# A four-stage transformer kernel: operations called in a new order on every engine, smaller first gate batches, and the head rsqrt moved from GpSimd to VectorE

## The edit

Every operation becomes a function of one group, and the step of each engine calls these functions in a new order. The skews are finer: a group's attention runs at step i-19 and the last addition of stage d at i-30, eleven steps apart where it was five; the fronts follow a list (FRONT). The gate chains take 2, 2, 4, 4 and 4 groups instead of 4, 4, 4 and 4, and each is called in five pieces among other work of VectorE. The sync engine issues all loads of x and context ahead of the gate DMAs, and all stores last. TensorE's waits for a bank to be read out are kept for each bank.

Some work moves. The head 1/sqrt leaves GpSimd for eight small VectorE operations (an integer seed and two refinements). The clamp and the rounding step of stage b leave VectorE for GpSimd, with an absolute value on ScalarE in place of the exponent mask. The division of the window weights moves behind the product: one VectorE operation less on 128x256, and the addition of stage c in four parts. One GpSimd operation of the window (off) goes, and the distance is used for both.

```diff
+    FRONT = [0, 0, 1, 2, 3, 3, 4, 4, 5, 6, 7, 8, 9, 10, 11, 12]
+    CHAIN = [1, 3, 5, 9, 13]
+    CHAIN_GROUPS = [[0, 1], [2, 3], [4, 5, 6, 7], [8, 9, 10, 11], [12, 13, 14, 15]]
+    STEPS = 126
+    CHAIN_OF = [c for c, groups in enumerate(CHAIN_GROUPS) for _ in groups]
+    QUAD_OF = [slice(32 * n, 32 * n + 32) for groups in CHAIN_GROUPS for n in range(len(groups))]
+    ROWS_OF = [slice(0, 32 * len(groups)) for groups in CHAIN_GROUPS]
...
-                    pool.tensor_tensor(h_rstd[:, 0:8], h_var[:, 0:8], half_power[:, 0:8], ALU.pow).then_inc(h_rstd_ready, 1)
-                    pool.wait_ge(h_var_ready, g + 1)
-                    if started(g):
-                        pool.wait_ge(h_n_ready, g)
-                    pool.tensor_tensor(h_rstd[:, 8:16], h_var[:, 8:16], half_power[:, 8:16], ALU.pow).then_inc(h_rstd_ready, 1)
...
+            def b_clamp(g):
+
+                pool.wait_ge(normed_ready[B_], TPG * g + TPG)
+                if started(g):
+                    pool.wait_ge(x_q_ready, g)
+                pool.tensor_scalar(clipped[:, :], normed[B_][:, :, :].rearrange("p j d -> p (j d)"), FP8_MAX, -FP8_MAX, ALU.min, ALU.max)\
+                    .then_inc(clipped_ready, 1)
+
+            def b_magic(g):
+
+                pool.wait_ge(b_abs_ready, g + 1)
+                if started(g):
+                    pool.wait_ge(x_q_ready, g)
+                pool.tensor_scalar(magic[:, :], b_abs_x[:, :], FP8_MAX * ROUND_E4M3, 1.5 * E4M3_MIN_NORMAL * ROUND_E4M3, ALU.min, ALU.max)\
...
+                if works(i, 30):
+                    d_add(i - 30)
+                if works(i, 24):
+                    b_magic(i - 24)
+                if works(i, 24):
+                    b_shifted(i - 24)
+                if works(i, 22):
+                    a_add(i - 22)
+                if works(i, 25):
+                    c_rstd(i - 25)
+                for g in fronts(i, 17):
+                    a_rstd(g)
+                if i == 17:
                     make_constants()
...
+                if works(i, 29):
+                    d_square(i - 29)
+                if works(i, 27):
+                    c_weigh(i - 27)
+                if works(i, 28):
+                    d_rstd(i - 28)
+                if works(i, 23):
+                    b_clamp(i - 23)
+                if works(i, 26):
+                    c_dist(i - 26)
+                if works(i, 20):
+                    v_center(i - 20)
+                if works(i, 22):
+                    b_rstd(i - 22)
+                if works(i, 21):
+                    h_scale(i - 21)
...
+            def b_abs(g):
+
+                act.wait_ge(normed_ready[B_], TPG * g + TPG)
+                if started(g):
+                    act.wait_ge(magic_ready, g)
+                act.activation(b_abs_x[:, :], normed[B_][:, :, :].rearrange("p j d -> p (j d)"), ACT.Abs, scale=ROUND_E4M3).then_inc(b_abs_ready, 1)
...
+            def h_newton(g):
+
+                dve.wait_ge(h_var_ready, g + 1)
+                dve.tensor_scalar(h_seed[:, :].bitcast(I32), h_var[:, :].bitcast(I32), -0.5, RSQRT_SEED, ALU.mult, ALU.add)\
+                    .then_inc(newton_step, 1)
+                dve.wait_ge(newton_step, 8 * g + 1)
+                dve.tensor_tensor(h_square[:, :], h_seed[:, :], h_seed[:, :], ALU.mult).then_inc(newton_step, 1)
+                dve.wait_ge(newton_step, 8 * g + 2)
+                dve.tensor_tensor(h_excess[:, :], h_square[:, :], h_var[:, :], ALU.mult).then_inc(newton_step, 1)
+                dve.wait_ge(newton_step, 8 * g + 3)
+                dve.scalar_tensor_tensor(out=h_bend[:, :], in0=h_excess[:, :], scalar=-10.0 / 3.0, in1=h_excess[:, :], op0=ALU.add, op1=ALU.mult)\
+                    .then_inc(newton_step, 1)
+                dve.wait_ge(newton_step, 8 * g + 4)
+                dve.scalar_tensor_tensor(out=h_near[:, :], in0=h_bend[:, :], scalar=5.0, in1=h_seed[:, :], op0=ALU.add, op1=ALU.mult)\
+                    .then_inc(newton_step, 1)
+                dve.wait_ge(newton_step, 8 * g + 5)
+                dve.tensor_tensor(h_square[:, :], h_near[:, :], h_near[:, :], ALU.mult).then_inc(newton_step, 1)
+                dve.wait_ge(newton_step, 8 * g + 6)
+                dve.scalar_tensor_tensor(out=h_slope[:, :], in0=h_square[:, :], scalar=-0.5 * NEAR * NEAR, in1=h_var[:, :], op0=ALU.mult,
+                                         op1=ALU.mult).then_inc(newton_step, 1)
+                dve.wait_ge(newton_step, 8 * g + 7)
+                if started(g):
+                    dve.wait_ge(h_n_ready, g)
+                dve.scalar_tensor_tensor(out=h_rstd[:, :], in0=h_slope[:, :], scalar=1.5, in1=h_near[:, :], op0=ALU.add, op1=ALU.mult)\
+                    .then_inc(newton_step, 1)
+
+            def h_apply(g):
+
+                dve.wait_ge(newton_step, 8 * g + 8)
+                if started(g):
+                    dve.wait_ge(h_s_ready, g)
+                dve.tensor_tensor(h_n[:, :, :].rearrange("p (k c) d -> p k c d", k=2), heads_ps[:, :, :, 0:DH],
+                                  h_rstd[:, :].rearrange("p (k c) -> p k c", k=2).unsqueeze(3).to_broadcast([P, 2, 8, DH]),
...
+            def c_add(g):
+
+                dve.wait_ge(win_in_psum, g + 1)
+                dve.wait_ge(rden_ready, g + 1)
+                for j in range(TPG):
+                    dve.scalar_tensor_tensor(out=x_all[:, g, j, :], in0=bank[5][:, P * j:P * j + P], scalar=rden[:, j:j + 1],
+                                             in1=x_all[:, g, j, :], op0=ALU.mult, op1=ALU.add).then_inc(stage_c_done, 1)
...
+                if works(i, 20):
+                    h_apply(i - 20)
+                for g in fronts(i, 16):
+                    a_shift(g)
+                if works(i, 26):
+                    c_sum(i - 26)
+                if works(i, 28):
+                    d_gate(i - 28)
+                if works(i, 25):
+                    c_edges(i - 25)
+                if works(i, 23):
+                    b_add(i - 23)
+                if works(i, 25):
+                    c_max(i - 25)
+                if works(i, 21):
+                    b_shift(i - 21)
+                for c in chains(i, 17):
+                    chain_split(c)
+                for g in fronts(i, 15):
+                    a_stats(g)
+                if i == 15:
+                    prepare_gate_weights()
+                if works(i, 23):
+                    c_stats(i - 23)
+                for c in chains(i, 16):
+                    chain_abs(c)
+                if works(i, 27):
+                    d_mix(i - 27)
...
+                for c in chains(i, 16):
+                    chain_z(c)
+                if works(i, 22):
+                    b_round(i - 22)
+                if i == 17:
                     prepare_weights()
...
+                for g in fronts(i, 17):
+                    v_mean_copy(g)
+                for c in chains(i, 16):
+                    chain_log(c)
+                if works(i, 26):
+                    c_add(i - 26)
+                if works(i, 23):
+                    c_shift(i - 23)
+                if works(i, 25):
+                    c_ends(i - 25)
+                if works(i, 20):
+                    b_stats(i - 20)
+                for c in chains(i, 16):
+                    chain_max(c)
+                if works(i, 26):
+                    d_stats(i - 26)
+                if works(i, 19):
+                    h_norm(i - 19)
+                if works(i, 19):
+                    h_spread(i - 19)
+                if works(i, 24):
+                    c_pos(i - 24)
+                if works(i, 26):
+                    d_shift(i - 26)
+                if works(i, 19):
+                    h_newton(i - 19)
...
-                    dve.tensor_scalar(magic[:, :].bitcast(U32), clipped[:, :].bitcast(U32), 0x7F800000, None, ALU.bitwise_and)\
-                        .then_inc(expo_ready, 1)
...
+            def store(g):
+
+                sp.wait_ge(stage_d_done, g + 1)
+                sp.dma_start(out_dram[g], x_all[:, g, :, :]).then_inc(stored, 16)
...
+                if works(i, 110):
+                    store(i - 110)
+                for c in chains(i, 29):
+                    spread_parts(c)
+                for g in fronts(i, 0):
+                    load(g)
                 if i == 0:
...
                     load_weights()
...
+                for g in fronts(i, 29):
                     spread_gates(g)
...
+
+            for i in range(STEPS):
...
+            def wait_read_out(*used):
+
+                for b in used:
+                    for semaphore, count in read_out[b]:
+                        pe.wait_ge(semaphore, count)
...
+                if works(i, 28):
+                    value(i - 28)
+                if works(i, 23):
+                    ffn(i - 23)
+                if works(i, 24):
+                    c_transposes(i - 24)
+                if i == 17:
                     transpose_weights()
-
-            steps(step)
```

(197 more changed lines are left out.)

1537 lines of the change are left out of this document (657 added, 880 removed).

## What the kernel has to compute

```python
def _L0_xattn_ref(q, k, v, igate_kernel, igate_bias, fgate_kernel, fgate_bias, outnorm_scale):
    gate_in = jnp.concatenate([q, k, v], axis=-1)
    ig = gate_in @ igate_kernel + igate_bias
    fg = gate_in @ fgate_kernel + fgate_bias
    ...
    hs = _mlstm_parallel_stabilized(qh, kh, vh, ig, fg)
    hn = _multihead_layernorm(hs, outnorm_scale)
...
def _mlstm_parallel_stabilized(q, k, v, igate_preact, fgate_preact):
    log_fg = jax.nn.log_sigmoid(fgate_preact)
    cs = cumsum of log_fg, with a zero in front
    log_D = causal(cs_i - cs_j) + igate_preact_j
    max_log_D = jnp.max(log_D, axis=-1, keepdims=True)
    D = jnp.exp(log_D - max_log_D)
    C = qk * D
    normalizer = jnp.maximum(jnp.abs(jnp.sum(C, axis=-1, keepdims=True)), jnp.exp(-max_log_D))
    C_norm = C / (normalizer + EPS_BACKEND)
    return jnp.einsum('bhst,bhtd->bhsd', C_norm, v)
...
# stage a (gated cross attention), b (fp8 linear), c (window attention), d (token-mixing FFN)
x = x + _L0_xattn_ref(_layernorm(x, axis=-1), ctx_1024, ctx_1024, ...)
x = x + _L0_ffn_ref(_layernorm(x, axis=-1), L0_ffn_weight_fp8, L0_ffn_bias, ...)   # x rounded to e4m3, linear
x = x + _L1_xattn_ref(ctx_1024, _layernorm(x, axis=-1), L1_xattn_W_a, L1_xattn_W_p, L1_xattn_V_p)
x = x + _L1_ffn_ref(_layernorm(x, axis=-1), L1_ffn_W_r, L1_ffn_W_k, L1_ffn_W_v, L1_ffn_mu_r, L1_ffn_mu_k)
```

## Baseline

| | |
|---|---|
| time, median of 3 runs | 528.65 us (528.25 to 528.85) |
| time of the profiled execution | 528.52 us |
| span of the profile | 526.8 us |
| TensorE (PE) busy | 387.4 us, 74% |
| VectorE (DVE) busy | 319.3 us, 61% |
| ScalarE (ACT) busy | 282.6 us, 54% |
| GpSimd (POOL) busy | 294.6 us, 56% |
| mean granted TensorE clock | 0.815 |
| the chain that ended last | issue 37%, POOL 21%, PE 19%, DVE 11%, ACT 7% |

### Its profile

The page is one execution under the profiler, slowest core; times in us unless marked ns, Lnnn a source line. Parts: engine busy times, 40 slices in busy tenths (PEclk is TensorE's granted clock), DMA queues, the critical chain, the costliest instruction groups (busy, mean ns, idle before and its releaser), DMA issues.

```text
span 526.8 us, 12932 instructions
## 1 busy us (share of the span) xinstructions
PE 387.4 (74%) x4436; PEld 284.8 (54%) x4454; DVE 319.3 (61%) x1185; ACT 282.6 (54%) x671; POOL 294.6 (56%) x388
## 2 busy tenths in 40 slices
PE   2237359779597979886979897868987877775655
PEld 1124136547384757654857665746665655653633
DVE  1311543346966867689649577896978868736330
ACT  2215423235356776774468776537576576565530
POOL 2363100664448576775467776667787786843321
PEclk9999655565566898897598999778999989879776
DMA  4212221110101010200100000001000000000000
GB/s 114 81 41 59 66 61 41 44 41 1 45 18 39 6 44 22 61 4 12 31 4 21 4 22 23 2 12 30 22 2 22 22 2 22 21 2 21 22 20 20
DMA packets 31779, 15.12 MB, mean 29 GB/s; under 512 B 4731, under 2 KB 31714, under 8 KB 31714
## 3 DMA queue, kind: packets, MB, share of 16 engines
q1 hardware_dynamic: 31714, 14.30, 9.7%
HBM read 8.85 MB, written 4.19 MB: 25 GB/s over the span
## 4 chain that ended last, share of the span: by engine, by line
issue 37%; POOL 21%; PE 19%; DVE 11%; ACT 7%; SPq 3%; DMA 1%; POOLq 1%; DVEq 0%; ACTq 0%
POOL h_rstd L542 3%; POOL h_s L587 2%; POOL x_all L600 2%; PE banks L1338 2%; POOL clipped L568 2%; ACT normed_b L694 2%; PE banks L1347 2%; ACT normed_c L673 2%; POOL x_all L606 2%; PE banks L1348 2%; POOL k_act L549 2%; POOL rstd_a L497 1%; POOL rstd_d L531 1%; POOL rstd_b L511 1%; PE banks L1463 1%
## 5 line engine op out<-in xcount | busy, mean ns | idle before, releaser
L538 POOL TENSOR_TENSOR h_rstd<-h_var,half_power 128x8 f32<-128x8 f32 x16 | 27.2, 1698 | 31.9 <-DVE h_var L1071 31.9
L673 ACT ACTIVATE normed_c<-x_all,shift_c,rstd_c 128x128 f32<-128x128 f32 x64 | 26.4, 483 | 19.7 <-DVE shift_c L980 19.6
L1347 PE MATMUL banks<-w_mix,x_now 128*128 128x128 f32 x128 | 31.7, 337 | 1.6 <-ACT k_relu L715 1.6
L1338 PEld LDWEIGHTS banks<-vp_col,hid 100*128 100x128 f32 x128 | 17.1, 208 | 26.8 <-ACT hid L709 26.8
L793 ACT ACTIVATE normed_a<-x_all,shift_a,rstd_a 128x128 f32<-128x128 f32 x64 | 26.2, 489 | 8.8 <-DVE shift_a L861 8.7
L1348 PE MATMUL banks<-w_mix,x_prev 128*128 128x128 f32 x128 | 30.3, 326 | 0.0
L728 ACT ACTIVATE normed_d<-x_all,shift_d,rstd_d 128x128 f32<-128x128 f32 x64 | 26.3, 482 | 5.5 <-DVE shift_d L1089 5.5
L595 POOL TENSOR_TENSOR pg<-prob,gauss 128x256 f32<-128x256 f32 x16 | 11.6, 726 | 31.4 <-DVE prob L1187 31.4
L1338 PE MATMUL banks<-vp_col,hid 100*128 100x1 f32 x128 | 18.5, 265 | 12.8 <-ACT hid L709 12.8
L765 ACT ACTIVATE prob<-scm,neg_max 128x64 f32<-128x64 f32 x64 | 17.0, 336 | 18.5 <-DVE neg_max L1158 18.5
L1347 PEld LDWEIGHTS banks<-w_mix,x_now 128*128 128x128 f32 x128 | 24.5, 239 | 4.4 <-issue 4.4
(11 more groups left out here) (206 smaller groups left out, 1243.3 us busy)
## 6 DMA issues: line engine op xcount, KB each, us to landing
x_all<-in_x_dram SPq DMA_DIRECT2D x16, 256.0 KB, 2.9
ctx_all<-in_ctx_dram SPq DMA_DIRECT2D x16, 256.0 KB, 3.3
out_dram<-x_all SPq DMA_DIRECT2D x16, 256.0 KB, 2.3
gate_rows<-gate_cols SPq DMA_DIRECT2D x128, 2.0 KB
group_parts<-parts SPq DMA_DIRECT2D x48, 20.0 KB, 1.8
w_raw<-in_L_ffn_weight_fp_dram SPq DMA_DIRECT2D x1, 64.0 KB
w_raw<-in_L_xattn_W_a_dram SPq DMA_DIRECT2D x1, 64.0 KB
w_raw<-in_L_ffn_W_r_dram SPq DMA_DIRECT2D x1, 64.0 KB
```

Of the source, the lines that this page charges most:

```text
L538: pool.tensor_tensor(h_rstd[:, 0:8], h_var[:, 0:8], half_power[:, 0:8], ALU.pow).then_inc(h_rstd_ready, 1)
L673: act.activation(normed[C_][:, j, :], x_all[:, g, j, :], ACT.Identity, bias=shift[C_][:, j:j + 1], scale=rstd[C_][:, j:j + 1]).then_inc(no ...
L1338: last = pe.matmul(z_ps[:, j:j + 1], hid[:, P * j:P * j + P], vp_col[:, :], start=True, stop=True)
L1347: pe.matmul(bank[7][:, tokens], x_now[:, tokens], w_mix[:, 0, :], start=True, stop=False)
```

## Measured

The edit saved 9.1% of the run time.

The changed kernel takes 481.43 us (median of four executions) against 528.45 us. One of the four ran in a slow state and took 634.45 us; the other three, 477.85 to 482.88 us, give the ratio 0.9088 (95% interval 0.9028 to 0.9148), so 9.1% less. The profiled execution took 477.85 us with a span of 475.7 us, 51.1 us less than the span before.

The account below looks back on a forecast made before the run. The prediction took order and dependences, carried by GpSimd's queue, to set the step, and TensorE to bound it at about 22 us after the change. Sum: 528.65 - 42 - 13 - 15 + 8 = about 467 us, range 430 to 522.

Parts of the forecast that it names:

- main mechanism: Between groups: longer skews hide most handovers and the head powers leave GpSimd's queue, shortening the step from 24.5 to 24.9 us.
- the steps and chains: Steps between groups: 16 x 2.6 = 42 us less; gate chains, split and interleaved: some 13 us back of 3 x 9.
- GpSimd's queue, with the two powers in it, carries the step: Ordinary step: no engine full; order and dependences set it, carried by GpSimd's queue with the two head powers, 3.4 us.
- The bound of the step, TensorE at about 22 us: Step between groups: with most handovers hidden, TensorE, busy 21.1 us a group, bounds it at about 22 us.
- the first attention comes some 15 us sooner: Start: the first gate chain waits for two groups instead of four, bringing the first attention forward from 91.5 us by some 15.
- The price of the deeper pipeline, 8 us: Filling and draining of the pipeline: the longer skews were estimated to add 8 us.
- The rival of the prediction: Handovers in the new order keep the step at 24.6 us, six more skew steps cost: about 555 us; slower, chance 0.13.

## Afterwards

### Why the prediction was right, and which of its terms were off

The prediction was 467 us (430 to 522) for a measured 481.4 us: faster, and inside the range. Its main mechanism, a shorter step through longer skews with the powers out of GpSimd's queue, holds. Its terms were off in both directions: the steps and chains gained 16 us more than forecast, the start 10 us less, and the end cost 16 us more. That the sum came within 15 us is in part luck.

**The main cause.** The time fell because the step from one group's head norm to the next fell from 23.6 to 18.9 us on average, 71 us over 15 steps. The new order and the powers' leaving GpSimd make that together, and neither does alone. With all the new operations in the old order the kernel took 511.8 us, 3.0% less than before. With the new order and the powers left on GpSimd it took 512.4 us, 2.6% less. Both together took 481.4 us, 9.1% less. The other moved operations were in all three, so 2 to 3% may be theirs; no run left them out of the new order. The powers' move by itself, in the kernel before, left 529.3 us against 527.0 (at best 7 us less, by one of four executions). TensorE's granted clock is not the cause: it rose from 0.815 to 0.894, but with four gate chains of four groups the same time, 480.75 us, came at 0.834, and with half of the loads issued later an execution of 479.2 us came at 0.808.

**Why it takes both.** In the old order one group's stage c (the window attention) runs through VectorE, ScalarE and TensorE one after another inside a step. With the new operations a step without a front (the work that brings a new group in) took 22.2 us there, although VectorE was busy 14.2 us of it, GpSimd 13.0 us and TensorE 18.7 us. The new order spreads the serial work over several steps, and the late steps shrink until an engine's queue is full. With the powers on GpSimd that is GpSimd: 16.9 us busy in a step of 19.4 us. With the powers on VectorE the same step is 17.5 us, of which VectorE is busy 16.9 us. In the early steps GpSimd's queue is not full (busy 118.7 of 190 us), and there the handover costs, VectorE's variance to GpSimd and the powers back to VectorE: with the powers on GpSimd VectorE waited 28.8 us for them in the first nine steps, which took 190.5 us instead of 168.5, while two powers that nothing waited for cost 1 us there.

**That GpSimd's queue, with the two powers in it, carries the step, did not hold as read.** The prediction took it from the chain of waits of the kernel before, which returns to GpSimd in every step of the middle. But with the 1/sqrt moved to VectorE alone the step was 23.9 us instead of 23.6. In place of the powers GpSimd's wait for the window positions of stage c grew, from 19.5 to 48.8 us between 160 and 435 us. The chain named the queue that the waiting ended in, and not a work whose removal shortens the step.

**The bound of the step, TensorE at about 22 us, was too long.** The prediction took 21.1 us a group from one stretch of the kernel before, 662 matmuls in 55 us, and added some. But a step of that stretch held 296 matmuls (662 x 24.6 / 55), more than the 277 that a group has (4436 in all, over 16 groups). After the change the steps with a front, from 201 to 259 us, take 18.6 to 20.2 us, with TensorE busy 53.1 of 55 us at a granted clock of 0.95, and those without take about 17.5 us. There the bound passes to VectorE, which the prediction had not named. The two terms on the step and the chains together were -55 us; the stretch from first to last head norm gave -71 us.

**That the first attention comes some 15 us sooner was wrong.** It came 4.5 us sooner (first head norm at 90.3 us instead of 94.8). The step that failed is that a shorter wait for gates brings the first attention forward with it. With two groups the first gate chain does begin sooner, at 48.9 us instead of 59.7 with chains of four. But the other work of the start only moves behind it: the weights' preparation, the fronts of groups 2 and 3 and the constants keep TensorE's decay product until 73.0 us. With chains of four it starts at 70.1 us, the first head norm comes at 87.1 us, and the time is 480.75 us, the same. The loads issued ahead of the gate DMAs cost another 8 us: with half of them put behind, the first head norm came at 82.6 us.

**The price of the deeper pipeline, 8 us, was too little.** The prediction gave this as an estimate, and no row stood behind it. From the last head norm to the end are now 101.8 us instead of 77.4, +24.4 us. The new order makes that, and not the moved operations: with these in the old order the end took 74.6 us, and with the powers left on GpSimd in the new order 101.2 us. More groups are unfinished when the attention ends: before, the first group's last addition (195.9 us) came when VectorE had begun to weigh the scores of the sixth group, and now (242.2 us) it comes behind those of the ninth. The step numbers, eleven apart instead of five, overstate this, because they mix the programs of two engines. No run changed the skews alone.

**The rival of the prediction,** that handovers keep the step at 24.6 us in the new order, did not come about; but its form with the powers left on GpSimd shows how near it was: 21.4 us a step on average and 512.4 us.

What stays open: of the 31 us that the powers cost on GpSimd in the new order, two idle powers in the same place cost 10.7 us (492.1 us). The other 20 us come with the handover, by the waits and the steps above, but no run had the handover without the longer queue, and no other place for the powers has a time.

### What to carry to other kernels

Taking work off an engine paid here only where that engine's queue, and not a serial chain across engines inside the step, set the step: compare each engine's busy time in one step with the step's length before moving work, and do not take the queue that a chain of waits names for the one that sets the step. An order that spreads the serial chain over more steps makes queues matter that had room before, so test the order and the moved work together as well as apart. The new order with its longer skews is paid for at the end, here with 24 us of 71. Work that is taken out of the way of the first result has to leave its path, and not only move behind it.

### What the runs showed of the hardware

Three of VectorE's eight small operations take three to six times their length in the late steps of the changed kernel, and end just when a GpSimd operation ends. In an early step, from 152.41 us, while GpSimd stood idle or ran operations on 128x4, they took 0.20, 0.18 and 0.17 us. VectorE and GpSimd in the timeline of the changed kernel (start, duration, engine, line):

```profile
336.54 0.61 DVE L1132 TENSOR_SCALAR h_seed<-h_var 128x16 int32<-128x16 int32 x1
337.19 0.55 DVE L1135 TENSOR_TENSOR h_square<-h_seed 128x16 f32<-128x16 f32 x1
337.78 0.97 DVE L1137 TENSOR_TENSOR h_excess<-h_square,h_var 128x16 f32<-128x16 f32 x1
338.79 0.18 DVE L1139 SCALAR_TENSOR_TENSOR h_bend<-h_excess 128x16 f32<-128x16 f32 x1
```

```profile
336.52 0.61 POOL L548 TENSOR_SCALAR clipped<-normed_b 128x512 f32<-128x512 f32 x1
337.10 0.61 POOL L571 TENSOR_TENSOR dist<-iota,pos 128x256 f32<-128x256 f32 x1
337.67 1.05 POOL L522 TENSOR_TENSOR v_aug<-ctx_all,v_mean 128x512 f32<-128x512 f32 x1
```

The seed ends at 337.15 us, GpSimd's clamp at 337.13; the square at 337.74, the distance at 337.71; the excess at 338.75, the centring of v at 338.72. With two powers added on GpSimd that nothing waits for, the same three operations of VectorE ran beside a power and took 0.17 us each:

```profile
346.54 0.17 DVE L1140 TENSOR_SCALAR h_seed<-h_var 128x16 int32<-128x16 int32 x1
346.74 0.17 DVE L1143 TENSOR_TENSOR h_square<-h_seed 128x16 f32<-128x16 f32 x1
346.95 0.17 DVE L1145 TENSOR_TENSOR h_excess<-h_square,h_var 128x16 f32<-128x16 f32 x1
```

```profile
346.40 1.63 POOL L530 TENSOR_TENSOR idle_power<-ones,half_power 128x8 f32<-128x8 f32 x1
```

So the wait goes with GpSimd's wide operations, about 1.6 us in such a step of the changed kernel (0.61 + 0.55 + 0.97 less three times 0.17). The Trainium skill, "SBUF — State Buffer", section "SBUF: two separate sides", says that VectorE and GpSimd share one pair of ports, which a GpSimd operation holds for its whole length, and so does a VectorE operation in a 2-port performance mode or, against a GpSimd operation that reads SBUF, one with two SBUF inputs; the other engine then fully blocks. The first two fences agree with it. The last two do not: the square and the excess have two SBUF inputs, and the power of 1.63 us reads SBUF, but beside it they took 0.17 us each. That instruction did not hold VectorE up for its length; why is not shown.
